# A last graph product with float32r halves standing and a widened adjacency streaming past

### What is the reference?

```python
# layer 0: neighbour sum, bias, relu, then maximum over neighbours
o = max(adj @ (h @ W0) + b0, 0);  x += max over neighbours of o
# layer 1
x += concat(h, adj @ h) @ W1
# layer 2: hyperbolic ("ball") mean over neighbours
XW = mobius_matvec(W2, h); gamma = 2 / max(1 - |XW|^2, eps)
x += ball_maps(adj @ (gamma * XW) / (adj @ (gamma - 1)))
# layer 3: normalised product, then the 4 most similar nodes are added as edges
z = leaky_relu(lap(adj, h) @ W31 + b31)
S = exp(-distance(z, z) / 2), the 4 largest of each row kept, else 0
x += lap(S + adj, h) @ W32 + b32      # lap(A, x) = d * (A @ (d * x)), d = A.sum(-1) ** -0.5
```

### Which lines change?

- The last product (layer 3's second) goes by the form of passes w = 0 and w = 1, as w = 2: high halves and low halves stand, pieces widened by ScalarE alone stream through a ring of its own, laid over the row buffers of the keys, and the result is turned back for a group of four tiles at once.
- The gathers wait for tiles whose gathered rows have been used, no longer for tiles whose product has been taken. VectorE reads the product straight from PSUM.
- In pass w = 0 one cast of eight per group goes from GpSimd to ScalarE.
- The sum of x and a layer's result was written twice, to xg and to X; it is written to X alone, and the normalisation reads X.
- Output stores are issued by SyncE, no longer by ScalarE.

```diff
-ON_POOL = ((1, 2, 4, 5, 7), (1, 4, 7))
-ON_ACT = ((0, 3, 6), (0, 2, 3, 5, 6))
+ON_POOL = ((1, 2, 4, 7), (1, 4, 7), ())
+ON_ACT = ((0, 3, 5, 6), (0, 2, 3, 5, 6), (0, 1, 2, 3, 4, 5, 6, 7))
...
 # TensorE, after the keys
-            first_products(5, 2, None)
-            with pe.Fori(1, NG) as g:
-                for q in range(G):
-                    product(5, g, q, 2)
+            for g, c in FIRST_PAIR:
+                operand_of_pair(5, c)
+                wide_product(2, g, g, c)
+            def last_turn(g, r, first=False):
+                pe.wait_ge(s_wideT, g + 2 * NG - 1)
+                for c in range(NG):
+                    if first and c < 2:
+                        turn_back(2, c, c, True)
+                    if not first and c == 1:
+                        turn_back(2, g - 1, 1 - r)
+                    wide_product(2, g, r, c)
...
 # ScalarE, the keys' end and after
-            last_operand(NG - 1)
-            part1(5, NG - 1)
+            act.wait_ge(s_keyused, NT + 1)
+            widen(2, 0, 0)
+            last_operand(NG - 1)
+            widen(2, 0, 1)
+            act.wait_ge(s_keyused, NT + 2)
+            for g, c in FIRST_PAIR[2:]:
+                widen(2, g, c)
+            widen(2, 2, 0)
+            take_wide(2, 0, 0, True)
+            widen(2, 2, 1)
+            take_wide(2, 1, 1, True)
+            def last_turn(g, r, second=False):
+                for c in range(2 if second else 0, NG):
+                    if c == 3 and not second:
+                        take_wide(2, g - 1, 1 - r)
+                    widen(2, g, c)
...
 # GpSimd: operand (low writes the low halves), gathers
             with pool.Fori(0, NG) as g:
-                split(5, g)
+                low(5, g)
             def last_gathers(g, r, q):
                 t = g * G + q
-                pool.wait_ge(s_sum, NT + t + 2)
+                pool.wait_ge(s_gath_used, NT + t + 2)
...
-                    if not first_pair:
-                        pool.wait_ge(s_gath_used, NT + (g - 2) * G + q + 1 + 4)
...
 # VectorE: second_features (the pooling stage and the ball output are changed in the same way)
-                dve.tensor_tensor(xg[:, :, :], grp(X, g), tmp[:, :, :], ALU.add).then_inc(s_x, 1)
-                dve.tensor_tensor(grp(X, g), grp(X, g), tmp[:, :, :], ALU.add).then_inc(s_post, 1)
-                dve.wait_ge(s_post, c.up())
+                dve.tensor_tensor(grp(X, g), grp(X, g), tmp[:, :, :], ALU.add).then_inc(s_x, 1)
...
 # VectorE: last stage
+                dve.wait_ge(s_back, g + 2 * NG + 1)
                 for q in range(G):
-                    take_product(5, (g + NG) * G + q, q)
-                    dve.wait_ge(s_sum, (g + NG) * G + q + 5)
                     dve.wait_ge(s_gath2[r * G + q], 16 * TOP * (h + 1))
                     for k in range(TOP - 1):
                         dve.scalar_tensor_tensor(agg[:, q, 0:F], near[r * G + q][:, k, :], sg[:, q, k:k + 1],
-                                                 agg[:, q, 0:F], ALU.mult, ALU.add).then_inc(s_last, 1)
+                                                 agg[:, q, 0:F] if k else bank[2 + r][:, q * P:(q + 1) * P],
+                                                 ALU.mult, ALU.add).then_inc(s_last, 1)
```

More of the change, by code:

```diff
@@ L59, in program @@
     BPB = 512 // P
+    LAST_AT = 4 * P + 4 * G * F + 6 * NT * TOP + 32 * G
     ctx = ExitStack()
@@ L79, in program @@
             spare = shared.enter_context(nc.sbuf_tensor("partsA", [P, NT * FW], BF16))
+        with ExitStack() as shared:
+            shared.enter_context(nc.sbuf_tensor("last_stage_small", [P, LAST_AT // 2], F32))
+            last_low = shared.enter_context(nc.sbuf_tensor("last_low", [P, NT, F], F32R))
         ring3 = sb("adj_ring", [P, RING - 1, G, G * P], F32R)
@@ L82, in program @@
         partsA = spare[:, :].rearrange("p (t w) -> p t w", t=NT)
-        partsB = sb("partsB", [P, NT, FW], BF16)
+        with ExitStack() as shared:
+            partsB = shared.enter_context(nc.sbuf_tensor("partsB", [P, NT, FW], BF16))
+        last_high = sb("last_high", [P, NT, F], F32R)
+        last_turned = sb("last_turned", [P, 2, G * P], F32)
+        sb("partsB_end", [P, (NT * FW * 2 - NT * F * 4 - 2 * G * P * 4) // 4], F32)
         side = sb("side", [P, NT, F], F32)
@@ L86, in program @@
             rows = shared.enter_context(nc.sbuf_tensor("rows", [P, 2, N], F32))
+        with ExitStack() as shared:
+            last_adj = shared.enter_context(nc.sbuf_tensor("last_adj_ring", [P, RING, G, G * P], F32R))
+        last_ring = [last_adj[:, k, :, :] for k in range(RING)]
         over_sel = rows[:, 0, 0:NT * P // 2].bitcast(BF16).rearrange("p (t s) -> p t s", t=NT)
@@ L369, in wait_widened @@
             if k in ON_POOL[w]:
-                eng.wait_ge(s_wide_pool, e * len(ON_POOL[w]) + w * NG * len(ON_POOL[0]) + ON_POOL[w].index(k) + 1)
+                eng.wait_ge(s_wide_pool, e * len(ON_POOL[w]) + NG * sum(map(len, ON_POOL[:w])) + ON_POOL[w].index(k) + 1)
             else:
-                eng.wait_ge(s_wide_act, e * len(ON_ACT[w]) + w * NG * len(ON_ACT[0]) + ON_ACT[w].index(k) + 1)
+                eng.wait_ge(s_wide_act, e * len(ON_ACT[w]) + NG * sum(map(len, ON_ACT[:w])) + ON_ACT[w].index(k) + 1)
         def widen_waits(eng, w, g, c, who, fresh=False):
@@ L380, in widen_waits, with ring_of, wide_slot, turned @@
             eng.sem_inc(waited[who], 1)
-        def wide_slot(g, c):
-            return ring[slot_of(g, c)[1] % RING].rearrange("p b (q i) -> p q b i", q=G)
+        def ring_of(w, g, c):
+            return (last_ring if w == 2 else ring)[slot_of(g, c)[1] % RING]
+        def wide_slot(w, g, c):
+            return ring_of(w, g, c).rearrange("p b (q i) -> p q b i", q=G)
+        def turned(w, r):
+            return (last_turned if w == 2 else wideT)[:, r, :]
         def wide_source(c):
@@ L506, in _, with turn, store_out, last_pieces @@
             other_pieces(0)
[L508 to L515, removed]
-                    for q in range(G):
[L517 to L523, removed]
+            def turn(g, peeled):
+                for q in range(G):
+                    if peeled:
+                        wait_widened(sp, 0, NG - 1, 2 * q)
+                        wait_widened(sp, 0, NG - 1, 2 * q + 1)
+                    else:
+                        sp.wait_ge(s_lprod, g * G + q - G + 1)
+                    load_panel(g, q)
+            turns(sp, turn)
+            for c in range(NG):
+                sp.wait_ge(s_lprod, (NG - 1) * G + c // 2 + 1)
+                load_piece(0, c)
+            other_pieces(1)
+            def store_out(g, r):
+                sp.wait_ge(s_fin, g + 1)
+                sp.dma_start(out[ds(g * G * P, G * P), :].rearrange("(t p) f -> p t f", p=P),
+                             fin[:, r, :, :]).then_inc(s_out[r], 16)
+            for c in range(NG):
+                wait_widened(sp, 1, NG - 1, c)
+                load_piece(0, c)
+            for g, c in FIRST_PAIR:
+                wait_widened(sp, 2, g, c)
+                load_piece(g + 1, c) if g == 0 else load_piece(2, c)
+            def last_pieces(g, r):
+                for c in range(NG):
+                    wait_widened(sp, 2, g - 1, c)
+                    load_piece(g, c)
+                store_out(g - 3, r)
+            last_pieces(3, 0)
+            with sp.Fori(2, NG // 2) as h:
+                last_pieces(2 * h, 1)
+                last_pieces(2 * h + 1, 0)
+            for g in range(NG - 3, NG):
+                store_out(g, g % 2)
+            for r in range(2):
+                sp.wait_ge(s_out[r], 16 * (NG // 2))
             sp.wait_ge(s_g2, 16 * NG)
@@ L772, in wide_product @@
                     for k in range(2):
-                        i = pe.matmul(bank[r][:, :], halves[:, c * G + b, k, :], ring[slot_of(g, c)[1] % RING][:, b, :],
+                        part = (last_high, last_low)[k][:, c * G + b, :] if w == 2 else halves[:, c * G + b, k, :]
+                        i = pe.matmul(bank[r][:, :], part, ring_of(w, g, c)[:, b, :],
                                       start=(c == 0 and b == 0 and k == 0), stop=(c == NG - 1 and b == G - 1 and k == 1))
@@ L783, in turn_back @@
                 for q in range(G):
-                    i = pe.transpose(bank[2 + r][:, q * P:(q + 1) * P], wideT[:, r, q * P:(q + 1) * P], ident[:, :])
+                    i = pe.transpose(bank[2 + r][:, q * P:(q + 1) * P], turned(w, r)[:, q * P:(q + 1) * P], ident[:, :])
                 i.then_inc(s_back, 1)
@@ L888, in _ @@
             pe.wait_ge(s_keyrow, 8 * NT + 8)
-            first_products(5, 2, None)
-            with pe.Fori(1, NG) as g:
-                for q in range(G):
-                    product(5, g, q, 2)
+            for g, c in FIRST_PAIR:
+                operand_of_pair(5, c)
+                wide_product(2, g, g, c)
+            def last_turn(g, r, first=False):
+                pe.wait_ge(s_wideT, g + 2 * NG - 1)
+                for c in range(NG):
```

(75 more changed lines are left out.)

### What does the profiler show before the change?

The page is one execution under the profiler, slowest core; times in us unless marked ns, Lnnn a source line. Parts: engine busy times, 40 slices in busy tenths (PEclk is TensorE's granted clock), DMA queues, the critical chain, the costliest instruction groups (busy, mean ns, idle before and its releaser), DMA issues.

```text
span 1710.9 us, 31141 instructions
## 1 busy us (share of the span) xinstructions
PE 1514.7 (89%) x8740; PEld 920.4 (54%) x8740; DVE 1284.7 (75%) x3433; ACT 751.0 (44%) x1167; POOL 644.2 (38%) x830
## 2 busy tenths in 40 slices
PE   5999999956888878788867999999999999989996
PEld 4777777722333333476654666678744444445553
DVE  7799999965777777748884667752399999993544
ACT  3444444324555555336653222576556555550000
POOL 6333333356555656645531000233200000017776
PEclk8999999979899999899988999999999999999998
DMA  7687877533332233333311222434200000005553
GB/s 283 235 299 291 295 283 291 204 91 90 106 90 79 78 85 81 87 103 87 99 62 62 86 98 86 121 113 132 90 0 6 6 6 6 6 19 179 162 163 86
DMA packets 160459, 202.99 MB, mean 119 GB/s; under 512 B 11940, under 2 KB 133730, under 8 KB 152208
## 3 DMA queue, kind: packets, MB, share of 16 engines
q1 hardware_dynamic: 136000, 174.68, 30.7%
q0 software_dynamic: 11728, 21.33, 4.7%
q10 hardware_dynamic: 12672, 6.29, 1.2%
HBM read 178.85 MB, written 28.38 MB: 121 GB/s over the span
## 4 chain that ended last, share of the span: by engine, by line
PE 27%; DVE 16%; issue 8%; POOL 3%; ACT 2%; DMA 1%; DVEq 0%; ACTq 0%; POOLq 0%; SPq 0%
PE bank L707 13%; PE bank L773 8%; DVE partsA L2298 5%; PE bank L882 4%; POOL gath L1572 3%; DMA gath<-last_features,IDX 1%; PE bank L548 1%; PE bank L883 1%; DVE v L2077 1%; DVE X L2139 1%; DVE partsA L2330 1%; DVE partsA L2325 1%; DVE cand L2058 0%; DVE st L1618 0%; DVE agg L2371 0%
## 5 line engine op out<-in xcount | busy, mean ns | idle before, releaser
L707 PE MATMUL bank<-partsB,panel 128*128 128x387 bf16 (+1 forms) x2048 | 348.2, 331 | 22.5 <-POOL partsB L1324 16.2
L707 PEld LDWEIGHTS bank<-partsB,panel 128*128 128x128 fp8e4 x2048 | 201.4, 99 | 165.1 <-issue 15.9
L882 PE MATMUL bank<-wide,partsA 128*128 128x512 f32 x512 | 263.3, 596 | 6.3 <-ACT rows L1249 4.9
L627 PE MATMUL bank<-first,partsB 128*128 128x512 fp8e4 x768 | 200.3, 400 | 68.3 <-issue 51.7
L1762 DVE MAX8 cand<-bank 128x8 f32<-128x128 f32 x1024 | 216.2, 282 | 10.5 <-PE bank L590 6.4
L984 ACT ACTIVATE first<-bank 128x512 fp8e4<-128x512 f32 x256 | 139.0, 595 | 185.8 <-PE bank L614 185.8
L585 PE MATMUL bank<-partsA,panel 128*128 128x387 bf16 x1024 | 212.3, 329 | 6.4 <-DVE cand L1762 5.3
L773 PE MATMUL bank<-adj_ring,layer_halves 128*128 128x512 f32 x768 | 199.1, 411 | 15.9 <-ACT adj_ring L1001 6.1
L1452 POOL DMA_INDIRECT gath<-pool_features,idx_now x160 | 170.7, 1067 | 109.2 <-DMA gath<-pool_features,idx_now 44.8
L937 ACT ACTIVATE panel<-bank 128x1024 fp8e4<-128x1024 bf16 x128 | 130.8, 1023 | 146.5 <-PE bank L561 146.5
L1249 ACT COPY rows<-bank 128x512 f32<-128x512 f32 x256 | 133.3, 615 | 114.8 <-DVE partsA L2311 81.3
(11 more groups left out here) (284 smaller groups left out, 2128.1 us busy)
## 6 DMA issues: line engine op xcount, KB each, us to landing
rows<-in_adj SPq DMA_DIRECT2D x64, 1024.0 KB, 7.2
panel<-adjT_panels SPq DMA_DIRECT2D x192, 256.0 KB, 2.9
panel<-adjT_panels SPq DMA_DIRECT2D x64, 512.0 KB, 3.4
adjT_panels<-panel SPq DMA_DIRECT2D x32, 512.0 KB, 3.0
gath<-pool_features,idx_now POOLq DMA_INDIRECT x160, 2.6
overflow_maxima<-wide POOLq DMA_DIRECT2D x1, 2048.0 KB, 19.8
tail_maxima<-wide POOLq DMA_DIRECT2D x1, 2048.0 KB, 24.4
pool_features<-gsc ACTq DMA_DIRECT2D x8, 256.0 KB, 2.3
```

The lines of the kernel that those rows point to most:

```text
L627: i = pe.matmul(pool_bank[(j + b) % 4][:, :], pparts[:, j + b, k * FE:k * FE + F], first_slot[:, (j + b) % SLOTS, :], start=(k == 0), stop ...
L707: i = pe.matmul(bank[q][:, 0:3 * w], panel[:, q, j, :], of_block if w < FE else parts_of[u][:, j, :], start=(j == 0), stop=(j == NT - 1))
L882: pe.matmul(o[:, :], zs[:, q % 2, :], zT[:, c * 512:(c + 1) * 512], start=True, stop=False)
```

### How fast was the old version?

| | |
|---|---|
| time, median of 3 (lowest to highest) | 1716.15 us (1712.86 to 1718.14) |
| profiled execution: its own time / its span | 1712.6 us / 1710.9 us |
| TensorE matmul, busy | 1514.7 us (89%) |
| VectorE, busy | 1284.7 us (75%) |
| ScalarE, busy | 751.0 us (44%) |
| GpSimd, busy | 644.2 us (38%) |
| mean granted TensorE clock | 0.96 |

### What did the forecast say?

GpSimd's gathers were taken to bound the final stage, VectorE's chain the ball stage. 1716.15 + 15.7 (final stage) - 11 (ball stage) - 2 (pooling stage) = 1719 us, range 1706 to 1730 us.

### Did it help?

The edit hardly moved the run time (+0.31%).

The changed kernel took 1720.33 us (median of 34 runs, 1714.73 to 1727.86) against 1715.26 us (34 runs, 1712.33 to 1719.33): ratio 1.0031, 95% interval 1.0022 to 1.0039. It is slower, by about 5 us, which lies on the border between the forecast's "within 0.3%" and "slower".

A forecast was written before the change was run, and what follows sets the result against it.

The forecast's parts named there:

- within 0.3%: Whole kernel: the changed kernel's time stays within 0.3% of the kernel before; chance 0.38.
- slower: Whole kernel: the changed kernel takes longer than the kernel before, beyond 0.3%; chance 0.40.
- The final stage is bound by the gathers: Final stage: GpSimd issues 128 gathers without a break, 1.27 us each, so a faster product does not shorten it.
- The stall at the start: Final stage: after only 12 gathers GpSimd waits for the first turned-back product, resuming near 1571 us; +15.7 us.
- The second addition stood in VectorE's chain: Ball stage: VectorE's chain sets the pace, and dropping eight second additions into X gives some 9.7 us.
- the same addition in the pooling stage: Pooling stage: dropping the second addition into X there gives -2 us.
- The part that was feared: Ball stage: some of VectorE's stall will fall on the next instruction; no size of its own.
- The moved cast: Ball stage: one GpSimd cast fewer per group gives perhaps 1 us a group more, less stall falling on the next instruction.

### Why was the prediction right, and which terms were off?

**The outcome and its main cause.** The change makes the kernel slower because the last stage's gathers stand idle at its start. Their new wait lets them run three tiles ahead, and a tile is used only when the product of its whole group has been turned back, 35 us after the last search. GpSimd paused 22.7 us for it, and behind the last search the kernel took 192.7 instead of 172.1 us. With the gathers allowed eight tiles ahead and their indices in four buffers (and GpSimd's loop over the groups written out for that), the pause was gone, the stage took 171.8 us again, and the kernel ran in 1701.3 us instead of 1720.3. The earlier stages gave back most of the loss: the kernel before with the new last stage alone took 1736.8 us, and writing the sum to X alone plus the moved cast took 16 to 16.5 us off that.

**The final stage is bound by the gathers, so a faster product does not shorten it: right.** Both kernels issue 128 gathers at 1.27 us each with pauses and index copies. Taking half of them out brought the time from 1720.3 to 1671.2 us (one run), so the new product had some 49 us in hand. The old product was nearly a second bound. Its matmuls were busy for 155 of the 172.1 us behind the last search and ended at 1695.9 us, 6.4 us before the last gather's issue did. But VectorE, which needs both, waited for it once, at the first tile, and for the gathers 26 times (waits from 1520 us on; total us, times, longest):

```profile
DVE agg L2371 <- DMA gath<-last_features,IDX: 75.4, 26, 5.4
DVE agg L1698 <- PE bank L707: 4.5, 1, 4.5
```

What the kernel before would do with fewer gathers was not tried.

**The stall at the start, forecast as +15.7 us: the mechanism was right, the term too small.** By the traces it was 20.6 us, and 24.3 us with the new last stage alone. The forecast's count was 15 casts of 1.9 us and a copy behind the last search, the first tile used by 1571 us, which is 32 us behind the search. It was 36.9 us (1527.6 to 1564.5). What was left out are two waits of ScalarE for a piece, 2.81 and 2.90 us, 5.7 together; casts in a row took 1.81 us, so the 15 took 27.3 us and not 28.5. The order of the first two groups sets chunk 6 of group 1 right behind chunk 6 of group 0, and both use one piece buffer, so the load can start only when the cast just ahead has been made. The same holds for chunk 7. I had counted the casts and not the loads between them. The waits varied from kernel to kernel, 5.7 to 7.3 us in the five profiles with all four gathers.

**The second addition stood in VectorE's chain: right.** Eight additions were forecast to give 9.7 us by the chain, with some stall falling on the next instruction, and the same addition in the pooling stage 2 us. Dropping it in the kernel before gave 9.3 us, all of it ahead of the third product: 2.4 us up to the end of the pooling stage and 6.9 us in the ball stage. The part that was feared showed too: there the normalisation took 942 instead of 455 ns.

**The moved cast, forecast as about 1 us a group less what falls on others: too small.** Of the forecast -13 us, 11.7 were the addition's and hardly more than 1 the cast's. Measured were -8 to -9 us for the addition and -7.5 to -8.4 us for the cast, -16 to -16.5 us together. With the cast back on GpSimd the kernel took 1728.7 us instead of 1720.3. Not all of this is shown to be the ball stage's: in the two profiles the third product began 3.6 us later with the cast back, and another 2.9 us fell behind the last search, where no such cast is made. Why is open. The stalls of VectorE come from GpSimd's casts, as this stretch of the kernel before shows (timeline, start and duration):

```profile
826.52 2.30 POOL L1516 CAST adj_ring_last<-panel 128x2048 fp32r<-128x2048 fp8e4 x1 [1.56 <-PE bank L773]
826.98 2.38 DVE L2139 TENSOR_TENSOR X<-X,tmp 128x512 f32 x1
...
839.06 1.90 POOL L1516 CAST adj_ring<-panel 128x2048 fp32r<-128x2048 fp8e4 x1 [1.96 <-PE bank L773]
839.17 1.80 DVE L2109 TENSOR_TENSOR v<-v 128x4 f32<-128x4 f32 x1
```

An addition that takes 0.68 us by itself (at 849.02 us) takes 2.38 us when a cast has started just ahead. The Trainium skill, page "SBUF — State Buffer", section "Who interferes with whom", says that a VectorE instruction with two SBUF inputs contends with a GpSimd instruction that reads SBUF, and that the later one is blocked until the other is done; the trace agrees, with both ending within 0.6 us of each other. Such a stall lands on whatever VectorE has beside the cast. With the sum in X alone, the addition that is left took 1716 ns and the normalisation 942 ns. With the sum in X alone and the new last stage, but five casts a group still on GpSimd, the same two took 772 and 501 ns in their commonest forms, yet VectorE was busy 105.8 us between 756 and 877 us: the stalls had gone to others, such as operations on 128 x 4 elements of 1.75 to 1.85 us. It was the move of the cast to ScalarE that lowered this busy time, to 97.2 us. ScalarE took the cast in idle time: it was busy 60.66 of 82 us there.

**The sum.** 1719 us was forecast and 1720.3 measured, and that this is so close is in part luck. The loss was 5 to 7 us larger than forecast and the gain 3 to 3.5 us larger, which offset each other, and the sum started from 1716.15 us, the median of three runs, where 34 runs give 1715.26 us: the forecast change was +2.7 us, the measured one +5.1 us. The size of each part is known only to a few microseconds. Four kernels equal up to the last stage began the third product at 883.85, 876.83, 881.50 and 884.36 us in their profiles; why they differ was not tried.

### What carries over to other kernels?

When a product is exchanged, look at what runs beside it: here 128 gathers set the stage's length, and the new form only changed when they may start and how far ahead they may run. A form that finishes four tiles at once needs enough buffers, for the data and for the indices alike, to cover the wait for the first group. To size that wait, count the loads between two casts of one buffer, not the casts alone. Where VectorE's chain bounds and GpSimd casts beside it, moving a cast to an idle ScalarE can be worth about as much as dropping an instruction from the chain, here 7.5 to 8.4 us against 8 to 9 us.

### What did the runs show of the hardware?

- An instruction of VectorE on 128 x 4 elements is held nearly as long as one on 128 x 512: 1.80 us beside a GpSimd cast that began 0.11 us earlier, where its neighbours of that size take 0.15 to 0.18 us.
- GpSimd's issue of one indirect gather of 128 rows took 0.94 us and 0.30 us of pause, and in the last stage this hardly changed with what ran beside it: 162 us for 128 gathers in the kernel before, 164 us with the new product and no stall.
- ScalarE and GpSimd took the same time, 1.90 and 1.91 us on average, for the cast of 128 x 2048 elements from 8 bits to float32r.
